# GpSimd's biased residual sum ordered behind the power instead of behind the norm, and another order of the two streams

### What does this kernel compute?

```python
def _layernorm(x, axis=-1, eps=1e-05):
    m = jnp.mean(x, axis=axis, keepdims=True)
    v = jnp.var(x, axis=axis, keepdims=True)
    return (x - m) / jnp.sqrt(v + eps)
...
    x = x + _L0_xattn_ref(_layernorm(x, axis=-1), ctx_1024, ...)   # ends in  ... @ Wout + bout
    x = x + _L1_attn_ref(_layernorm(x, axis=-1), ...)              # ... @ Wo + bo
    x = x + _L1_xattn_ref(_layernorm(x, axis=-1), ctx_1024, ...)   # ... @ Wo + bo
    x = x + _L2_attn_ref(_layernorm(x, axis=-1), ...)              # ... @ Wo + bo
    x = x + _L2_xattn_ref(_layernorm(x, axis=-1), ctx_1024, ...)   # (... @ w_out + b_out) * tanh(gate)
    x = x + _L2_ffn_ref(_layernorm(x, axis=-1), ...)               # ... @ V2 + b2
```

### What does the change do?

In `biased_pool` the wait for the stream's norm is dropped, so that the sum of x and the bias may start as soon as GpSimd reaches it, which is right behind the power where both are issued in a row. All four lists of `TURNS` are replaced, and so are both strings of `HUMS`. The old strings hold 57 and 36 fillers, the new ones 48 and 34. The sets of instructions are otherwise the same.

```diff
@@ TURNS: all four lists are new; the first line of each @@
-TURNS = [[0, 6, 1, 1, 2, 1, 5, 2, 1, 6, 1, 1, 1, 3, 2, 1, 2, 1, 1, 5, 2, 1, 4, 3, 2, 5, 5, 4, 1, 4, 1, 1, 2, 1, 2, 1, 1,
...
-         [0, 2, 1, 1, 1, 3, 4, 5, 5, 4, 3, 1, 1, 6, 1, 1, 7, 6, 1, 2, 1, 2, 3, 1, 3, 3, 2, 2, 2, 2, 1, 1, 1, 3, 5, 1, 1,
...
-         [0, 1, 1, 1, 1, 1, 1, 5, 6, 4, 3, 1, 1, 2, 1, 8, 1, 1, 10, 1, 1, 4, 2, 1, 2, 1, 1, 1, 1, 3, 1, 2, 1, 2, 1, 1, 2,
...
-         [0, 1, 1, 4, 4, 1, 1, 1, 4, 2, 1, 2, 2, 1, 4, 3, 1, 1, 2, 1, 1, 2, 1, 1, 2, 2, 2, 2, 1, 1, 1, 1, 1, 2, 4, 2, 1,
-          1, 2, 1, 1, 1, 1]]
+TURNS = [[0, 1, 1, 2, 4, 5, 1, 1, 2, 1, 1, 6, 1, 2, 2, 2, 4, 6, 1, 8, 2, 1, 5, 1, 5, 2, 4, 7, 1, 2, 2, 1, 10, 1, 2, 6, 1,
...
+         [0, 1, 1, 5, 5, 5, 5, 4, 3, 1, 1, 6, 1, 1, 7, 6, 2, 3, 3, 2, 1, 1, 2, 1, 1, 1, 1, 1, 2, 3, 1, 1, 3, 4, 2, 2, 1,
...
+         [0, 1, 1, 1, 1, 1, 1, 4, 6, 5, 3, 1, 1, 2, 1, 8, 1, 1, 10, 1, 1, 4, 2, 1, 1, 1, 3, 4, 1, 2, 2, 1, 1, 4, 5, 3, 4,
...
+         [0, 1, 1, 3, 5, 4, 3, 1, 3, 1, 1, 1, 2, 1, 1, 1, 1, 2, 1, 1, 2, 1, 1, 2, 2, 2, 1, 1, 2, 1, 1, 4, 1, 1, 5, 2, 2,
+          1, 1, 1, 1, 1, 1]]

-HUMS = ['00000100001000000011011001111010100010110000000100001011111100100000101001110000000000011100000000000000000001000110110111111000100000000001000000010100000000001100111000000100000000000000000100010110000',
-        '00000100000000100010010100000000000000000000001011001101001000000000010001000000000000000000000000000000000000000000001000000000011010000000000000001000001100001001000111001011001010000000000001100101010']
+HUMS = ['00000000000000000000010001110010100010011000000001100011111100010100111010000000000000000100000000000000000000000010110111111000000010000000000000001100001000001010101010010001000000000000001100010010000',
+        '00000000000000001010000100000000100000000000001000101110001000000000000000000000000000000000001000000000000000000000100001110111010010000000000000001000001000000010000110001000110000000000001001000101110']
@@ -462,7 +461,6 @@
             if name == "L2x_bo":
                 pool.wait_ge(late_set, 3)
             pool.wait_ge(bias_in, 16)
-            pool.wait_ge(*at("xn_ready", 1))
             a, n = BAT[name]
             nc.gpsimd.tensor_tensor(z.xs, z.x, wide_bias[:, a:a + n], ALU.add).then_inc(z.sem["xs_ready"], 1)
```

### What did one profiled run look like?

One profiled execution on the slowest core, in us unless ns is written; L12 is line 12 of the kernel. 1 busy time (PEld: TensorE's weight loads), 2 busy tenths in 40 slices (PEclk: granted clock), 3 DMA queues, 4 the chain that ended last, 5 costly groups with the idle time before them and its releaser, 6 DMA issues.

```text
span 243.2 us, 5749 instructions; the slowest of 8 cores (242.3 to 243.2 us)
## 1 busy us (share of the span) xinstructions
PE 229.8 (95%) x2169; PEld 175.6 (72%) x2169; DVE 162.4 (67%) x538; ACT 140.3 (58%) x402; POOL 39.6 (16%) x92
## 2 busy tenths in 40 slices
PE   7989899999999999799999999889999998989996
PEld 3456467899999985475787645546887874759995
DVE  5275996656876658977853456988599245667555
ACT  3555573678878925786845334856258565326331
POOL 3063500000000011003013231001434320110000
PEclk9999999999999999999999999899999999999999
DMA  6999999600000029200000000000000000000000
GB/s 135 331 304 334 324 312 332 224 0 0 3 1 4 0 65 375 81 3 3 3 4 0 3 0 0 0 3 0 4 0 3 0 3 0 1 0 4 0 3 22
DMA packets 3921, 17.52 MB, mean 72 GB/s; under 512 B 563, under 2 KB 1459, under 8 KB 3126
## 3 DMA queue, kind: packets, MB, share of 16 engines
q1 hardware_dynamic: 3894, 17.16, 21.9%
HBM read 17.02 MB, written 0.13 MB: 71 GB/s over the span
## 4 chain that ended last, share of the span: by engine, by line
PE 67%; DVE 18%; ACT 4%; issue 4%; DMA 3%; POOL 2%; SPq 1%; DVEq 0%; ACTq 0%; POOLq 0%
PE ps L960 9%; PE ps L934 9%; PE ps L961 9%; PE ps L548 5%; PE ps L540 4%; DVE smx L619 4%; DVE p L623 3%; PE ps L430 3%; DMA small<-in_small 3%; PE ps L442 2%; PE ps L1419 2%; PE ps L506 2%; POOL rstd L411 2%; PE ps L1407 2%; PE ps L1172 1%
## 5 line engine op out<-in xcount | busy, mean ns | idle before, releaser
L411 POOL TENSOR_TENSOR rstd<-mv,neghalf 128x1 f32<-128x1 f32 x34 | 18.7, 551 | 146.5 <-DVE mv L407 140.7
L960 PE MATMUL ps<-xnT,w_all 128*128 128x128 f32 x192 | 37.9, 279 | 0.0
L961 PE MATMUL ps<-xnT,w_all 128*128 128x128 f32 x192 | 37.1, 275 | 0.0
L934 PE MATMUL ps<-w_all,hT 128*128 128x128 f32 x192 | 30.2, 276 | 0.0
L960 PEld LDWEIGHTS ps<-xnT,w_all 128*128 128x128 f32 x192 | 29.2, 192 | 0.9 <-issue 0.4
L961 PEld LDWEIGHTS ps<-xnT,w_all 128*128 128x128 f32 x192 | 29.1, 192 | 0.0
L1000 ACT ACTIVATE sg<-ps,gate_half 128x128 f32<-128x128 f32 x64 | 24.1, 377 | 8.6 <-PE ps L961 8.1
L430 PE MATMUL ps<-zeros_bf 128*128 128x512 bf16 x93 | 28.5, 382 | 0.0
L934 PEld LDWEIGHTS ps<-w_all,hT 128*128 128x128 f32 x192 | 25.6, 192 | 0.4 <-DVE acc L1105 0.4
L1058 DVE SCALAR_TENSOR_TENSOR hT<-sg,val 128x128 f32<-128x128 f32 x64 | 16.8, 287 | 11.3 <-ACT val L1001 11.0
L1001 ACT ACTIVATE val<-ps,cols 128x128 f32<-128x128 f32 x64 | 24.2, 379 | 0.0
(11 more groups left out here) (307 smaller groups left out, 432.4 us busy)
## 6 DMA issues: line engine op xcount, KB each, us to landing
w_all<-in_w SPq DMA_DIRECT2D x4, 1536.0 KB, 17.9
w_all<-in_w SPq DMA_DIRECT2D x1, 3076.0 KB, 11.0
w_all<-in_w SPq DMA_DIRECT2D x1, 2048.0 KB, 30.3
w_all<-in_w SPq DMA_DIRECT2D x5, 256.0 KB, 22.8
w_all<-in_w SPq DMA_DIRECT2D x1, 768.0 KB, 27.8
w_all<-in_w SPq DMA_DIRECT2D x1, 512.0 KB, 6.4
wide_bias<-in_wide_bias SPq DMA_DIRECT2D x1, 384.0 KB, 7.0
wt<-in_qw SPq DMA_DIRECT2D x1, 384.0 KB, 23.1
```

What stands on the lines that cost most here:

```text
L411: nc.gpsimd.tensor_tensor(z.rstd, z.mv[:, 1:2], neghalf[:, :], ALU.pow).then_inc(z.sem["rstd"], 1)
L934: ins = nc.tensor.matmul(z.bank[3][:, 0:D], z.hT[:, e % 2, b, :], m.weights(i, "out"), start=(b == 0), stop=(b == m.nb - 1))
L960: nc.tensor.matmul(gate_ps, m.weights(j, "gate"), z.xnT, start=True, stop=True)
L961: nc.tensor.matmul(value_ps, m.weights(j, "value"), z.xnT, start=True, stop=True).then_inc(z.sem["f_psum"], 1)
```

### How fast was the old version?

| what | value |
|---|---|
| median of 3 runs | 245.08 us |
| profiled execution: its own time | 244.96 us |
| profiled execution: span of its slowest core | 243.2 us |
| spans of the eight cores | 242.3 to 243.2 us |
| TensorE (PE) busy | 229.8 us, 95% of the span |
| VectorE (DVE) busy | 162.4 us, 67% |
| ScalarE (ACT) busy | 140.3 us, 58% |
| GpSimd (POOL) busy | 39.6 us, 16% |
| chain that ended last | PE 67%, DVE 18%, ACT 4%, issue 4%, DMA 3%, POOL 2% |

### What did the forecast say?

The prediction took TensorE to bound the kernel. To 245.08 us it added 0.6 us for five longer norms, counting nothing for dropped fillers or the rest of the new order: 245.7 us, between 244.1 and 247.2 us.

### What happened to the run time?

Change in run time: +1.5%.

The changed kernel takes 249.15 us, the median of 3 runs (248.06 to 249.44), against 245.08 us before: a ratio of 1.0152 with a 95% interval of 1.0120 to 1.0184. It is 4.1 us slower.

A forecast was written before the change was run, and what follows sets the result against it.

The forecast's parts named there:

- TensorE bounds the kernel, and the chain leaves it at the heads of blocks: Whole kernel: TensorE busy 229.8 of 243.2 us; at block heads the chain goes to statistics, power, norm and transpose.
- The norm beside a sum takes 0.12 us longer; five such norms on the path make 0.6 us: Block heads with an output bias: norm 0.47 instead of 0.35 us beside a sum, 5 x 0.12 = 0.6 us slower.
- The list of norms: Norms forecast on the path: those of the powers at 89.79, 92.16, 144.28, 150.10 and 196.22 us.
- the other three named powers: Powers at 92.16, 144.28 and 196.22 us, opening blocks with an output bias; their norms were each to lengthen by 0.12 us.
- that only GpSimd felt: Sum's wait for the norm: the finished sum is read a block later, so starting it earlier brings nothing to the end.
- A filler taken out of a wait leaves the wait: Eleven dropped TensorE fillers, 4.2 us busy, mostly in gaps: counted as none, at best 1.0 us off the path.
- The rest of the new order I can't price and take as neutral: New order of the two streams, apart from the dropped fillers: no term in the sum, its spread left to the range.
- The range: Whole kernel time: 244.1 to 247.2 us, with chances of 0.33 for faster, 0.22 for the same and 0.45 for slower.

### Why the prediction missed

The changed kernel was forecast at 245.7 us, 0.6 us slower, within 244.1 to 247.2 us, and took 249.15 us, 4.1 us slower. The direction was right and the size was not. **The main cause of the measured outcome is TensorE's clock on the slowest of the eight cores.** About 1.4 us of the 4.1 us are on every core: cores whose clock is undisturbed take 244.1 us instead of 242.7 us. The remaining 2.7 us are the clock of single cores. Some get the full clock only at about 10.3 us, and such a late core is 2 us longer; others fall to 1.2 GHz for a while in L2_attn, and a long drop costs 3.0 us. The metric is the slowest core, and in each of the three runs of the changed kernel that was one of these: in one run a core with a late clock (246.2 us), in the other two, the median run among them, a core with a long drop (247.3 and 247.6 us). Runs of the changed kernel in which no core had either are on record only with a part of the change taken back, and took 246.44 and 246.80 us (TensorE's first 10 us as before) and 246.71 us (the wait put back).

Point by point:

- *TensorE bounds the kernel, and the chain leaves it at the heads of blocks.* This held. After the change 60% of the chain is on TensorE and 24% on VectorE, and norms of 0.47 us stand on it.
- *The norm beside a sum takes 0.12 us longer; five such norms on the path make 0.6 us.* The price and the total were right for the stretch from the first residual sum to the last: with only the wait dropped it grew from 219.0 to 219.5 us, in four steps of about 0.12 us, each behind a norm of 0.47 us. The list of norms was not, so the total is in part luck: two steps belong to powers that were named (89.79 and 150.10 us), two to others (26.90 and 192.86 us on core 3 of the kernel before), and behind the other three named powers the norm stayed at 0.35 us, as GpSimd reaches the sum only after that norm. In the new order the term is hidden, not gone: with the wait put back there, two norms on the path gave back 0.12 us each, but a sum now lengthened another VectorE instruction from 0.33 to 0.45 us and cost 0.15 us, and the stretch is 220.6 instead of 220.7 us. The Trainium skill, page "SBUF — State Buffer", section "Who interferes with whom", says that `tensor_scalar` can enter VectorE's two-port modes and in them contends with GpSimd, and that the one issued first holds the shared ports for its whole instruction while the other is fully blocked. The trace agrees that they contend: 0.35 becomes 0.47 us. It shows no full block: a sum of 0.45 us that starts 0.06 us earlier would hold up the norm by 0.39 us, and 0.12 us was measured.
- *The dropped wait is one "that only GpSimd felt", and otherwise only gives the norm company.* **This failed, and it had no term in the sum.** With only the wait dropped the kernel took 247.98 us, not 245.7 us: 38 of 80 cores had a clock drop in L2_attn, 11 of them a long one, against 34 and 6 of 288 before. Two of the three runs of the changed kernel take their time from such long drops. In the new order 14 of 112 cores had one without the wait, and 1 of 64 with it.
- *"A filler taken out of a wait leaves the wait", so the eleven fillers count nothing, at best minus 1.0 us.* **This failed too, and it stands first in the program.** Fillers were priced by TensorE's time only. Two of those dropped stood ahead of the first attention scores. With just these two left out of the kernel before, 16 of 80 cores were late, against 1 of 288 before. With the matmuls of the changed kernel's first 10 us put back as before, none of 32 was. On a late core the first group of score matmuls takes 2.09 us instead of 1.14 us. The Trainium skill, page "TensorE: Matmul & The Clock Gate", section "What's actually happening", says that the array starts throttled, that activity releases it, and that the point of release varies from run to run of the same kernel. These runs agree: in one execution of the changed kernel the full clock came at 4.7 to 5.8 us on five cores and at 10.3 and 10.5 us on two.
- *"The rest of the new order I can't price and take as neutral."* **This failed too.** With the old fillers and the wait, the new order makes the stretch 2.4 us longer (221.4 against 219.0 us); with the new fillers and no wait 0.8 us (220.7 against 219.9 us). The steps in one line: 219.0 before, 219.5 with the wait dropped, 219.9 with the new filler places as well, 220.7 with the new order as well. Of these 1.7 us the cores gain some back ahead of the stretch, which they enter about 0.2 us earlier, so that their spans grow by 1.4 us. Of the last 0.8 us one place is shown: a wait for stream 1's transposed norm came to stand ahead of stream 0's next matmul in L2_attn, TensorE idled 0.55 us there, and moving that wait back gave 0.5 us.
- *The range.* Its spread was laid around a sum for one core. It had no term for eight cores of which the slowest counts, though the trace of before held a sign: its slowest core, with a clock of 0.993, takes 0.7 us more from its first residual sum to its last than the other seven (219.7 against 219.0 us).

One cause is shown but not explained. Dropping the wait in the kernel before, and nothing else, raised the share of cores with a clock drop in L2_attn from 34 of 288 to 38 of 80. Taken over all kernels it is 50 of 432 with the wait and 90 of 272 without, and for long drops alone 8 and 27. The traces tie the drop to the moment of the first full clock: all 14 cores with a drop in a profiled execution got it between 5.5 and 7.0 us, and the drop began 150.2 us later on each of them. Another 13 cores with a first full clock in that range had none, nor had any of the 41 cores on which it came earlier or late (12 cores have no record of it). Of the cores in the range 3 of 10 dropped with the wait and 11 of 17 without. The rows around 156 us, at full speed, differ only in tenths of a microsecond (TensorE idles 0.95 us instead of 0.81 us ahead of one group), and the new order with the wait kept has the same 0.95 us and only 2 drops in 24 cores. By what the shift brings the drop about stays open. So does the rest of the new order's cost beside the one place.

### What carries over to other kernels?

A filler has two prices: the time of its engine, and the clock that it keeps. Before fillers near the start are dropped or moved by a new order, look up on which cores and when the full clock is first granted, by the length of one matmul group on every core. Where the metric is the slowest of eight cores, add to the sum for one core how often a core is disturbed: a mishap that strikes one core in six at random leaves only about one run in four free of it (5/6 to the eighth power is 0.23). And when two streams are woven by step counts, an order of matmuls that looks unchanged can still have moved a wait ahead of the other stream's work; compare the waits and not only the order.

### What did the runs show of the hardware?

- The stretch from the first residual sum to the last is the same to 0.1 us on all undisturbed cores of a kernel (221.4 us on all eight with the new order alone; cores with a late first clock included), so differences of 0.1 to 0.5 us, which the run times don't resolve, can be read from it.
- The first full clock comes at one of two places, about 4 to 7 us or about 10 to 10.6 us, and the later one costs 2 us. With both fillers ahead of the first scores 1 of 400 cores was late (the kernel before, the same without the wait, the changed kernel with its first 10 us as before), without them 49 of 256, with one of them behind the scores 6 of 48.
- A norm from SBUF takes 0.47 instead of 0.35 us beside a GpSimd sum, and a `tensor_tensor` of VectorE (kT) 0.45 instead of 0.33 us, while the sum keeps its 0.45 us. A norm from PSUM takes 0.41 us beside one, where others take 0.40 to 0.41 us; these are rows of core 0 before:

```profile
145.56 0.46 POOL L467 TENSOR_TENSOR xs<-x,wide_bias 128x128 f32<-128x128 f32 x1
...
145.59 0.41 DVE L415 TENSOR_SCALAR xm<-ps,mv,rstd 128x128 f32<-128x128 f32 x1 [0.17 <-POOL rstd L411]
```
